# Attention in a three-layer block: the shift-and-normalise pass moved from VectorE to GpSimd, GpSimd's scaling and masking written with other instructions

**Profiler page.** One profiled execution on the slowest core, in us unless ns is written; L12 is line 12 of the kernel. 1 busy time (PEld: TensorE's weight loads), 2 busy tenths in 40 slices (PEclk: granted clock), 3 DMA queues, 4 the chain that ended last, 5 costly groups with the idle time before them and its releaser, 6 DMA issues.

```text
span 881.5 us, 16135 instructions
## 1 busy us (share of the span) xinstructions
PE 683.7 (78%) x4824; PEld 578.0 (66%) x4824; DVE 669.0 (76%) x1531; ACT 484.7 (55%) x1132; POOL 478.5 (54%) x730
## 2 busy tenths in 40 slices
PE   4039999964748988888888888888986706999992
PEld 4039999952336766666666666666665506999992
DVE  5516656636979999999999999999995743667553
ACT  2105556421267777777787777777863113456440
POOL 1431221413438888889988888888980170222311
PEclk9999999995988999999999999999997756999997
DMA  9666466951000000000000000000000024463404
GB/s 267 177 208 208 126 220 217 226 179 44 0 1 1 1 2 1 1 0 0 0 0 0 0 0 0 0 0 0 1 1 1 0 89 155 147 231 127 134 10 155
DMA packets 47637, 64.56 MB, mean 73 GB/s; under 512 B 4214, under 2 KB 41082, under 8 KB 47600
## 3 DMA queue, kind: packets, MB, share of 16 engines
q1 hardware_dynamic: 43760, 55.78, 20.9%
q0 software_dynamic: 3840, 8.32, 2.7%
HBM read 47.37 MB, written 18.91 MB: 75 GB/s over the span
## 4 chain that ended last, share of the span: by engine, by line
PE 51%; DVE 16%; issue 13%; ACT 10%; DMA 5%; POOL 4%; SPq 1%; ACTq 0%; DVEq 0%; POOLq 0%
PE ps L967 8%; ACT exps_ L698 6%; PE ps L928 6%; PE ps L852 5%; PE ps L853 5%; PE ps L851 5%; PE ps L833 4%; PE ps L834 4%; PE ps L835 4%; PE ps L942 4%; DVE nmax L1224 4%; DMA dispatched<-zeros 3%; DVE exps_ L1244 3%; POOL dispatched L486 2%; ACT weightsT L712 1%
## 5 line engine op out<-in xcount | busy, mean ns | idle before, releaser
L698 ACT ACTIVATE exps_<-ps,nmax 128x1024 f32<-128x1024 f32 (+7 forms) x256 | 190.3, 743 | 68.4 <-DVE nmax L1224 67.6
L1224 DVE TENSOR_REDUCE nmax<-ps 128x1 f32<-128x1024 f32 (+7 forms) x256 | 190.1, 743 | 10.1 <-PE ps L929 9.8
L558 POOL TENSOR_TENSOR exps_<-exps_,coef 128x1024 f32<-128x1024 f32 (+7 forms) x128 | 161.2, 1259 | 10.0
L506 POOL DMA_INDIRECT xpert_rows_by_assignment<-ysb,place x48 | 56.7, 1182 | 197.1 <-ACT ysb L634 191.7
L928 PE MATMUL ps<-kst,qst 128*128 (+4 forms) x384 | 131.1, 409 | 26.1 <-ACT exps_ L698 25.1
L967 PE MATMUL ps<-weightsT,vst 128*32 128x128 f32 x1152 | 150.4, 277 | 0.0
L1138 DVE SCALAR_TENSOR_TENSOR hlo<-ps,hhi 128x320 fp32r<-128x320 f32 x128 | 63.0, 492 | 92.3 <-ACT hhi L626 92.3
L1236 DVE CUSTOM_DVE_ANT_0 exps_<-exps_ 128x1024 f32<-128x1024 f32 (+7 forms) x128 | 129.4, 1011 | 0.9 <-POOL exps_ L558 0.9
L967 PEld LDWEIGHTS ps<-weightsT,vst 128*32 128x32 f32 x1152 | 115.8, 110 | 20.3 <-issue 11.3
L942 PE MATMUL ps<-const,exps_ 128*128 128x128 f32 x576 | 99.0, 282 | 29.5 <-DVE exps_ L1244 29.3
L626 ACT ACTIVATE hhi<-ps 128x320 fp32r<-128x320 f32 x128 | 56.0, 437 | 119.7 <-PE ps L835 119.7
(11 more groups left out here) (138 smaller groups left out, 1286.7 us busy)
## 6 DMA issues: line engine op xcount, KB each, us to landing
w1raw<-in_L_ffn_w SPq DMA_DIRECT2D x16, 1024.0 KB, 6.1
w2raw<-in_L_ffn_w SPq DMA_DIRECT2D x16, 1024.0 KB, 8.9
dispatched<-zeros SPq DMA_DIRECT2D x2, 2570.0 KB, 22.7
dsp<-dispatched SPq DMA_DIRECT2D x16, 257.0 KB, 5.4
rows<-xpert_rows_by_assignment SPq DMA_DIRECT2D x16, 256.0 KB, 4.6
dsp<-dispatched SPq DMA_DIRECT2D x16, 128.5 KB, 5.5
xpert_rows_by_assignment<-zeros SPq DMA_DIRECT2D x1, 2048.0 KB, 9.9
x<-in_L_attn_x SPq DMA_DIRECT2D x2, 512.0 KB, 4.0
```

Of the source, the lines that this page charges most:

```text
L558: pool.tensor_tensor(e1, e1, coef[:, u % UB:u % UB + 1].to_broadcast([P, (t + 1) * P]), ALU.mult).then_inc(s_scaled, 1)
L698: act.activation(ex[u % UB][s][:, 0:n], score_region(u, s)[:, 0:n], ACT.Exp, bias=nmax[:, u % UB, s:s + 1], scale=1.0, accum_out=zsum[:, u ...
L1224: dve.tensor_reduce(nmax[:, u % UB, s:s + 1], score_region(u, s)[:, 0:n], AX_X, ALU.max, negate=True).then_inc(s_nm, 1)
```

**Timings so far.**

| what | before |
|---|---|
| time, median of 3 runs | 884.29 us (884.18 to 884.39) |
| span of the profiled execution | 881.5 us |
| PE busy | 683.7 us, 78% |
| DVE busy | 669.0 us, 76% |
| ACT busy | 484.7 us, 55% |
| POOL busy | 478.5 us, 54% |
| chain that ended last, by engine | PE 51%; DVE 16%; issue 13%; ACT 10%; DMA 5%; POOL 4% |
| attention's two score maxima, DVE line 1224 | 256 instructions, mean 743 ns |
| VectorE's subtraction with row maximum, line 1236 | 128 instructions, mean 1011 ns |

**Task.**

```python
x = x + 0.5 * ffn(layernorm(x))      # 8 experts, top 2
x = x + attn(layernorm(x))           # 1024 tokens, 16 heads, depth 16
x = x + 0.5 * ffn(layernorm(x))

# in attn, for each head:
energy = where(causal, -1e30, q @ k)                # two energies, a = 0, 1
scores = softmax(energy / sqrt(16))
diff   = scores[0] - lam * scores[1]
diff   = where(causal, -1e30, diff)
diff   = softmax(diff)
att    = diff @ v                                   # then RMS norm, output projection
```

**Modification.** GpSimd masks the diagonal block with a select, not by adding the table. It multiplies the second exponentials by two scalars for each partition in one pass, `zlam` and `zrec`, so the small product `coef` and its semaphore are gone. The pass that shifts and normalises the difference, which VectorE ran, is now run by GpSimd one unit late, right behind the scaling of the next unit; VectorE instead computes the negated, normalised maximum of 128 rows x 1 in a small instruction. The loops over pairs of heads on GpSimd, ScalarE, TensorE and VectorE are written out as straight code.

```diff
             def attention():
+                masked = pool.to_reg(NEG)
...
                     pool.wait_ge(s_exp, 4 + 2 * (8 * h + u) + 1)
-                    pool.tensor_tensor(e0, e0, const[:, C_CAUSAL:C_CAUSAL + P], ALU.add)
-
-                    b = u % UB
+                    pool.affine_select(out=e0, in_=e0, pattern=[[-1, P]], compare_op=ALU.is_ge, fill=masked, base=0, channel_multiplier=1)
                     pool.tensor_tensor(zlam[:, b:b + 1], zsum[:, b, 0:1], lam[:, bass.ds(h, 1)], ALU.mult).then_inc(s_zlam, 1)
                     pool.wait_ge(s_zlam, 8 * h + u + 1)
 
                     pool.wait_ge(s_zrec, 8 * h + u + 1)
-                    pool.tensor_tensor(coef[:, b:b + 1], zlam[:, b:b + 1], zrec[:, b, 1:2], ALU.mult).then_inc(s_coef, 1)
-                    pool.wait_ge(s_coef, 8 * h + u + 1)
-                    pool.tensor_tensor(e1, e1, coef[:, u % UB:u % UB + 1].to_broadcast([P, (t + 1) * P]), ALU.mult).then_inc(s_scaled, 1)
+                    pool.tensor_scalar(e1, e1, zlam[:, b:b + 1], zrec[:, b, 1:2], ALU.mult, ALU.mult).then_inc(s_scaled, 1)
+
+                def shift(h, u):
+
+                    b, n = u % UB, (TILES[u] + 1) * P
+                    e0 = ex[b][0][:, 0:n]
+                    pool.wait_ge(s_negmax, 8 * h + u + 1)
+                    pool.tensor_scalar(e0, e0, zrec[:, b, 0:1], negmax[:, b:b + 1], ALU.mult, ALU.add).then_inc(s_dif, 1)
 
                 def head(h, hh, last):
                     for u in range(8):
                         scale(h, u)
+                        if u > 0:
+                            shift(h, u - 1)
+                        elif h > 0:
+                            shift(h - 1, 7)
...
-                with pool.Fori(0, H // 2 - 1) as i:
-                    for hh in range(2):
-                        head(2 * i + hh, hh, False)
+                for h in range(H - 2):
+                    head(h, h % 2, False)
                 head(H - 2, 0, False)
                 head(H - 1, 1, True)
+                shift(H - 1, 7)
...
-                def shift(h, u):
-
-                    b, n = u % UB, (TILES[u] + 1) * P
-                    e0 = ex[b][0][:, 0:n]
+                def negate_max(h, u):
+
+                    b = u % UB
                     dve.wait_ge(s_dmax, 8 * h + u + 1)
-                    dve.tensor_scalar(e0, e0, dmax[:, b:b + 1], zrec[:, b, 0:1], ALU.subtract, ALU.mult).then_inc(s_dif, 1)
+                    dve.tensor_scalar(negmax[:, b:b + 1], dmax[:, b:b + 1], zrec[:, b, 0:1], -1.0, ALU.mult, ALU.mult).then_inc(s_negmax, 1)
...
-                            shift(ready[0], ready[2])
+                            negate_max(ready[0], ready[2])
...
-                with dve.Fori(1, H // 2 - 1) as i:
-                    for hh in range(2):
-                        head(2 * i + hh, hh, False, False)
+                for h in range(2, H - 2):
+                    head(h, h % 2, False, False)
```

More of the change, by code:

```diff
@@ L255, in build @@
             zlam = sba("zlam", [P, UB])
-            coef = sba("coef", [P, UB])
             unused = sba("unused", [P, 1])
             dmax = sba("dmax", [P, UB])
+            negmax = sba("negmax", [P, UB])
             exps_ = sba("exps_", [P, 2 * UB, S])
@@ L341, in build @@
         s_exp = sem("score_region_free")
-        s_coef = sem("second_factor_ready")
         s_scaled = sem("second_scaled")
@@ L346, in build @@
         s_dmax = sem("difference_max_ready")
+        s_negmax = sem("shift_ready")
         s_dif = sem("difference_ready")
@@ L544, in scale @@
                     t = TILES[u]
-                    e0 = ex[u % UB][0][:, t * P:(t + 1) * P]
-                    e1 = ex[u % UB][1][:, 0:(t + 1) * P]
+                    b = u % UB
+                    e0 = ex[b][0][:, t * P:(t + 1) * P]
+                    e1 = ex[b][1][:, 0:(t + 1) * P]
                     pool.wait_ge(s_exp, 4 + 2 * (8 * h + u) + 1)
-                    pool.tensor_tensor(e0, e0, const[:, C_CAUSAL:C_CAUSAL + P], ALU.add)
-                    b = u % UB
+                    pool.affine_select(out=e0, in_=e0, pattern=[[-1, P]], compare_op=ALU.is_ge, fill=masked, base=0, channel_multiplier=1)
                     pool.tensor_tensor(zlam[:, b:b + 1], zsum[:, b, 0:1], lam[:, bass.ds(h, 1)], ALU.mult).then_inc(s_zlam, 1)
@@ L743, in attention @@
                 head(1, 1, False, False)
-                with act.Fori(1, H // 2 - 1) as i:
-                    for hh in range(2):
-                        head(2 * i + hh, hh, False, False)
+                for h in range(2, H - 2):
+                    head(h, h % 2, False, False)
                 head(H - 2, 0, False, False)
@@ L993, in attention @@
                 head(1, 1, False, False)
-                with pe.Fori(1, H // 2 - 1) as i:
-                    for hh in range(2):
-                        head(2 * i + hh, hh, False, False)
+                for h in range(2, H - 2):
+                    head(h, h % 2, False, False)
                 head(H - 2, 0, False, False)
```

**Forecast.** VectorE was taken to bound attention at 3.0 us a unit, and after the change GpSimd with the subtraction, and TensorE. A gain of 0.19 us a unit over 128 units, 24 us, made 860 us, range 838 to 890.

**Outcome.** The kernel now needs 0.64% more time.

The changed kernel took 889.25 us (median; 888.67 to 890.91) beside 884.18 us of the kernel before in the same job: ratio 1.0064, 95% interval 1.0044 to 1.0085. It is 0.6% slower: a small loss, but the fastest run of the changed kernel (888.67 us) lies above the slowest of the kernel before (884.39 us). The forecast was 860 us, faster.

A forecast was written before the change was run, and what follows sets the result against it.

The forecast's parts named there:

- VectorE sets the pace and partly stands still beside GpSimd's passes: In attention: VectorE, busy 39.6 of 40 us, sets 3.0 us a unit; its 2.31 us subtraction partly waits for a GpSimd pass.
- A one-input pass takes 0.57 of a two-input pass, 0.72 us a unit: GpSimd's scaling, 1.26 us a unit with two inputs, falls to 0.72; two such passes take 1.44 us.
- The select costs what the addition did: GpSimd's masking by select takes as long as the masking addition, so its own work stays near 2.7 us a unit.
- So the limit passes to GpSimd with the subtraction, and to TensorE, and 0.19 us a unit is gained: VectorE falls to about 2.4 us a unit; TensorE's 2.66 us leaves at most 0.34, of which 0.19 is gained.
- The shift reaches the transposes later: Through GpSimd's queue the shift comes later to the transposes, so only 0.19 of at most 0.34 us a unit is gained.
- Slower if GpSimd's two-scalar pass or its select is no faster than what it replaces: Strongest slower case: GpSimd gains about 1.0 us a unit, 0.6 absorbed, giving about 935 us; chance of slower 0.24.
- Writing out the loops is nothing: Writing out the head loops as straight code was counted as no change in time.

**Why the prediction was wrong.**

The forecast was 860 us, a gain of 24 us; measured were 889.25 us, a loss of 5. The time lies just inside the stated range of 838 to 890 us, but that is luck: the way to a slower time that the forecast named was not the one taken. The main cause: the shift and normalise pass, moved to GpSimd, costs more there than all the rest of the change brings. With that pass alone put back on VectorE the kernel took 857.88 us, 0.9691 of the kernel before, while the whole change took 1.0064 of it.

- *VectorE sets the pace and partly stands still beside GpSimd's passes.* Right. It was busy 39.6 of 40 us. The unit was a little longer than the 3.0 us read from one stretch: the first and last subtraction give 3.11 us, and TensorE, at 34.64 of 40 us over eight stretches, needed 2.69 us of it, so it left 0.42 us, where the forecast had 0.34. With only GpSimd's instructions made shorter, VectorE's subtraction fell from 1.01 to 0.81 us and its shift from 0.78 to 0.59 us, and the kernel gained 27 us. That is about the 24 us forecast for the whole change, from a part of it. The Trainium skill, page "SBUF — State Buffer", section "Who interferes with whom", says that a VectorE instruction with two SBUF inputs and a GpSimd instruction that reads SBUF exclude each other, the later one waiting for all of the earlier one. The trace agrees: the subtraction beside GpSimd's pass ended 0.54 us after the pass had.
- *A one-input pass takes 0.57 of a two-input pass, 0.72 us a unit.* The direction was right and the size was off: the pass over 1024 elements took 1.20 us against 1.89, a ratio of 0.63. A unit's scaling took 1.06 us and its shift 0.93 us with their standing still, 1.99 us for both where 1.44 was put in.
- *The select costs what the addition did.* It was cheaper, 0.41 us against 0.71. That takes back 0.30 of the 0.55 us by which the passes were longer, and shorter small instructions (the multiplication by lambda 0.34 to 0.21 us, a copy 0.51 to 0.41) take back most of the rest: GpSimd was busy 34.32 of 40 us, which at 3.15 us a unit is 2.70 us, and the forecast had 2.7. VectorE was busy 2.48 us a unit (31.52 of 40), where 2.4 was forecast, though the terms of the forecast add up to 2.3 (39.62 us over 13.3 units is 2.98, less 0.78, plus 0.1). TensorE was busy 2.71 us (34.47 of 40).
- *So the limit passes to GpSimd with the subtraction, and to TensorE, and 0.19 us a unit is gained.* This is the step that failed. A unit took 3.15 us though none of the three had more than 2.71 us to do in it. The forecast reckoned with busy times and a later start of the transposes, and put GpSimd's new wait for VectorE's negated maximum at nothing. The idle time that GpSimd had in a unit before, 0.36 us (4.66 of 40), was to shrink; it grew to 0.45 us (5.68 of 40), and 0.33 us of idle time a unit (35.8 us over 108 units) is that wait. VectorE computes the value behind a subtraction that itself stands still beside GpSimd's pass. Computing it one row maximum sooner, with nothing else changed, took the kernel from 1.0064 to 0.9867 of before.
- *The shift reaches the transposes later.* TensorE waited 31.4 us for it between 300 and 660 us, hardly more than the 28.4 us of the kernel before. The pass's own length on the way to its own transposes is not the whole cause. With the shift on GpSimd cut to one column the time was 0.9712 of before; with a full pass over an unused tile put back behind it, of which no transpose needs the result, 1.0110. GpSimd was full in that last kernel (38.7 of 40 us), so a part for that length is not ruled out.
- *Slower if GpSimd's two-scalar pass or its select is no faster than what it replaces.* That was not how it came out slower; both are faster.
- *Writing out the loops is nothing.* Right: alone it measured 0.9987 (0.9973 to 1.0001).

The 33 us that the move costs (1.0064 - 0.9691) can be split roughly; each ratio is good to about 0.002, or 2 us. A pass of the same widths on GpSimd, unused by anyone, with the shift left on VectorE, costs 21 us (0.9691 to 0.9926): it fills GpSimd, from 26.88 to 38.65 of 40 us. Making that pass the shift itself, which frees VectorE of it but puts GpSimd behind VectorE's negated maximum, costs a further 12 us net (0.9926 to 1.0064). And 17 us come back when VectorE computes the negated maximum ahead of a row maximum instead of behind it (1.0064 to 0.9867). The handover with a one-column pass costs 2 us (0.9712 against 0.9691), net of the shift that VectorE is spared. So the handover is cheap while GpSimd has room, and dear once the pass has taken the room: then GpSimd's wait for VectorE, which holds up everything behind it in GpSimd's queue, and VectorE's standing still for GpSimd go into the time. That last sentence is my reading of these five ratios and of the timeline (1.77 us of waiting behind a 1.56 us subtraction of which 1.02 us is standing still), not a measurement by itself.

How the 21 us divide between GpSimd's occupation and the exclusion with VectorE stays open. No run had the one without the other. The unused pass took 1.19 us a unit with its standing still, where 0.94 us had been free and passes of these widths took 0.82 us in the kernel that computes the negated maximum sooner, so the exclusion has a part in GpSimd's being full; how large, these runs do not show.

**What to carry to other kernels.**

Before taking a pass off the busiest engine, ask whether the engine that gets it has room for it, with the time that the two engines stand still for each other included. If the pass then needs a value from the giver, add up not only the busy times but also each wait that the move creates, and look for idle time that can absorb it: here a wait of 91.5 us did little harm on a GpSimd with room, and one of 35.8 us went with the loss on a GpSimd with less. Where two engines exclude each other, shorten the instructions of the less busy one first; here that alone gave 3.1%, and the move took it back. Before moving work, add a pass of its size that nobody uses to the receiving engine and time it: here, beside GpSimd's new instructions, it showed 21 us of cost.

**What the runs showed of the hardware that was not expected.**

GpSimd's two-scalar passes in the changed kernel, shift and scaling, kept apart by shape, between 300 and 660 us:

```profile
L563 POOL TENSOR_SCALAR exps_<-exps_,zrec,negmax 128x1024 f32<-128x1024 f32 x14 | 16.8, 1199 | 0.0
...
L563 POOL TENSOR_SCALAR exps_<-exps_,zrec,negmax 128x512 f32<-128x512 f32 x14 | 10.8, 771 | 24.8 <-DVE negmax L1250 24.8
...
L556 POOL TENSOR_SCALAR exps_<-exps_,zlam,zrec 128x128 f32<-128x128 f32 x14 | 6.3, 450 | 1.5
```

From 128 to 1024 elements it grows by 0.75 us, 0.84 ns an element, with some 0.34 us fixed. The Trainium skill, page "GPSIMD Engine Reference", section "Elementwise — side-by-side cycle accounting", gives 1.03 cycles an element for up to two operations. At the 1.2 GHz of the same page that is an estimate of 0.86 ns; the trace agrees, with 0.84. The two-input pass of the kernel before, 0.43 us at 128 and 1.89 us at 1024 elements, grows by 1.63 ns an element.

The select over 128 elements took 0.29 us where nothing stood in its way, and 1.27 us beside a subtraction. VectorE's one-column negated maximum took 0.20 us, twice the 0.1 us put in for it. VectorE's row maxima, which read PSUM, show no such stretching: 1.21 us for 1024 elements in both kernels.
